# Two narrow attentions in one block each, and identity products on TensorE at the heads of stages

## What was changed

A product of the identity with itself is added at six places on PE. Its result goes to a bank region that nobody reads. And the class `NarrowLoop` takes the body of `narrow_attention`, engine by engine, so that the projections' block runs it itself behind waits for the operands; the loads for the next stage are issued in that block. In the latent attention four temporary tiles of the projections now lie in the loop's `prob` buffers.

```diff
+    def keep_busy(self, pe, bank, n):
+        for _ in range(n):
+            pe.matmul(bank[:, 0:P], self.ident[:, :], self.ident[:, :], start=True, stop=True)
 # ffn0, ffn1 and experts2, PE:
             for n in range(QUADS):
                 tr.tensor(pe, n)
+                k.keep_busy(pe, k.banks[:, 4, :], 2)
 # experts2, PE, ahead of that loop:
+            k.keep_busy(pe, k.banks[:, 4, :], 10)
 # Experts.tensor, after the up products of unit 1:
+            if self.gated and isinstance(v, int) and v == 0:
+                self.k.keep_busy(pe, self.k.r6, 26)
             pe.wait_ge(self.hidden_ready, v + 1)
 # latent_attention, PE:
                 pe.transpose(k.ps[0][0:L2, 0, D:2 * D], w["kvd"], k.ident[:, :]).then_inc(down_turned, 1)
+                k.keep_busy(pe, k.banks[:, 2, :], 8)
                 pe.wait_ge(downT_ready, 1)
 # attention2 (latent_attention likewise):
+            loop = NarrowLoop(k, ctx, "l2xa", nw, wo, None)
...
                 sp.wait_ge(nw.masks_in, 32)
+                load_next(sp)
...
+                pool.wait_ge(nw.masks_in, 32)
+                pool.wait_ge(k_ready, QUADS)
+                loop.gpsimd(pool)
...
+                pe.wait_ge(q_ready, QUADS)
+                pe.wait_ge(k_ready, QUADS)
+                pe.wait_ge(v_ready, 2 * QUADS)
+                pe.wait_ge(nw.ones_ready, 4)
+                loop.tensor(pe)
...
+                loop.scalar(act)
...
+                dve.wait_ge(biased, QUADS)
+                loop.vector(dve)
-        narrow_attention(k, "l2xa", nw, wo, None, load_next)
 # latent_attention
+            early = [p[:, :, :].rearrange("p h k -> p (h k)") for p in loop.prob]
+            turned_q, turned_k = early[0][:, 0:QUAD], early[0][:, QUAD:2 * QUAD]
+            mask32, unit32 = early[1][:, 0:2 * SEQ], early[1][:, 2 * SEQ:4 * SEQ]
```

More of the change, by code:

```diff
@@ L2582, in values_vector, with __init__ @@
         return dve.tensor_tensor(v, bank.rearrange("p (c n) -> p c n", n=16), mask, ALU.mult)
[L2585 to L2590, removed]
+class NarrowLoop:
+    AHEAD = 2
+    LAST = H // GROUP_HEADS - 1
+    LAST_HEADS = slice(LAST * GROUP_HEADS, H)
+    def __init__(self, k, ctx, tag, nw, wo, mask, residual=None):
+        self.k, self.nw, self.wo, self.mask = k, nw, wo, mask
+        self.base = k.x if residual is None else residual
+        self.scale = 8.0 ** -0.5
@@ L2591, in sb @@
         def sb(name, shape):
-            return ctx.enter_context(nc.sbuf_tensor(f"{tag}_{name}", shape, F32))
+            return ctx.enter_context(k.nc.sbuf_tensor(f"{tag}_{name}", shape, F32))
         def sem(name):
[L2595 to L2641, removed]
-                    for b in range(2):
[L2643 to L2717, removed]
-                    act.copy(probT[:, 4 * a:4 * a + 4, :], T[:, a, :].rearrange("p (c q) -> p c q", q=P)).then_inc(
-                        probT_ready, 1)
-                if t + 1 < TILES:
-                    exp(t + 1)
-                if t >= 1:
-                    copy_headsT(t - 1)
-                if t + AHEAD < TILES:
-                    copy_last(t + AHEAD)
-            copy_headsT(TILES - 1)
@@ L2728, in _ @@
-        @block.vector
-        def _(dve):
-            def softmax(u):
-                scores = S.rearrange("p g (h k) -> p g h k", k=SEQ)
-                tops = top[u % 2][:, :].rearrange("p (g h) -> p g h", h=GROUP_HEADS)
-                dve.wait_ge(scored, u + 1)
-                after(dve, last_shifted, u - 1)
-                dve.tensor_reduce(tops, scores, AX.X, ALU.max).then_inc(top_ready, 1)
-                after(dve, turned, 2 * (u - 1))
-                dve.wait_ge(top_ready, u + 1)
-                dve.tensor_tensor(prob[u % 2][:, :, :].rearrange("p (g h) k -> p g h k", h=GROUP_HEADS)[:, 0:LAST],
-                                  scores[:, 0:LAST],
-                                  tops[:, 0:LAST, :].rearrange("p g (h a) -> p g h a", a=1).to_broadcast(
-                                      [P, LAST, GROUP_HEADS, SEQ]),
-                                  ALU.subtract).then_inc(shifted, 1)
-            def divide(t):
-                dve.wait_ge(weighed, 2 * t + 2)
-                o = O[:, 0:VCOLS].rearrange("p (c n) -> p c n", n=PAIR)
-                r = share[t % 2][:, :].rearrange("p (c a) -> p c a", a=2)
-                dve.reciprocal(r, o[:, :, 16:18]).then_inc(share_ready, 1)
-                dve.wait_ge(share_ready, t + 1)
-                after(dve, heads_turned, t - 1)
-                dve.tensor_tensor(heads[t % 2][:, :].rearrange("p (c a n) -> p c a n", a=2, n=8),
-                                  o[:, :, 0:16].rearrange("p c (a n) -> p c a n", n=8),
-                                  share[t % 2][:, :].rearrange("p (c a o) -> p c a o", a=2, o=1).to_broadcast(
-                                      [P, H // 2, 2, 8]), ALU.mult).then_inc(heads_ready, 1)
-            def update(t):
-                dve.wait_ge(projected, t + 1)
-                dve.tensor_tensor(base[:, t, :], base[:, t, :], projection, ALU.add).then_inc(updated, 1)
-                dve.wait_ge(updated, t + 1)
-                dve.bn_stats(k.stats[:, t, :], base[:, t, :]).then_inc(stats_done, 1)
-            for u in range(AHEAD):
-                softmax(u)
-            for t in range(TILES):
-                if t + AHEAD < TILES:
-                    softmax(t + AHEAD)
-                divide(t)
-                if t >= 1:
-                    update(t - 1)
-            update(TILES - 1)
@@ L2772, in _ @@
-        @block.gpsimd
-        def _(pool):
-            def spread_keys(u):
-                after(pool, scored, u - 1)
-                kt = nw.k[:, u * P:(u + 1) * P].rearrange("p (a n) -> p a n", a=1).to_broadcast(
-                    [P, GROUP_HEADS, P])
-                pool.tensor_tensor(keys[u % 2][:, :, :], kt, spread(nw.own[:, :], P), ALU.mult).then_inc(
-                    keys_ready, 1)
-            def shift_last(u):
-                pool.wait_ge(top_ready, u + 1)
-                pool.wait_ge(last_copied, u + 1)
-                last = prob[u % 2][:, last_heads, :]
-                pool.tensor_tensor(last, last, spread(top[u % 2][:, last_heads], SEQ), ALU.subtract).then_inc(
-                    last_shifted, 1)
-            for u in range(AHEAD):
-                spread_keys(u)
-            for u in range(TILES):
-                if u + AHEAD < TILES:
-                    spread_keys(u + AHEAD)
-                shift_last(u)
+            return Signals.new(k.nc, f"{tag}_{name}")
@@ new lines, in __init__ @@
+        self.keys = [sb(f"keys{i}", [D, GROUP_HEADS, P]) for i in range(2)]
+        self.prob = [sb(f"prob{i}", [P, H, SEQ]) for i in range(2)]
+        self.probT = sb("probT", [P, H // 2, P])
+        self.top = [sb(f"top{i}", [P, H]) for i in range(2)]
+        self.share = [sb(f"share{i}", [P, H]) for i in range(2)]
+        self.heads = [sb(f"heads{i}", [P, D]) for i in range(2)]
+        self.headsT = sb("headsT", [D, P])
+        self.S, self.T = k.banks[:, 0:4, 0:GROUP_HEADS * SEQ], k.ps[2]
@@ new lines, in __init__ @@
+        self.O, self.W = k.r6, k.r7
+        self.turned_heads, self.projection = self.W[:, 0:P], self.W[:, P:P + D]
+        self.keys_ready = sem("keys_ready")
+        self.scored = sem("scored")
+        self.top_ready = sem("top_ready")
+        self.shifted = sem("shifted")
+        self.exp_ready = sem("exp_ready")
+        self.turned = sem("turned")
+        self.probT_ready = sem("probT_ready")
+        self.weighed = sem("weighed")
+        self.share_ready = sem("share_ready")
+        self.heads_ready = sem("heads_ready")
@@ new lines, in __init__, with tensor, scores, turn @@
+        self.heads_turned = sem("heads_turned")
+        self.headsT_ready = sem("headsT_ready")
+        self.projected = sem("projected")
+        self.updated = sem("updated")
+        self.stats_done = sem("stats_done")
+        self.last_copied = sem("last_copied")
+        self.last_shifted = sem("last_shifted")
+    def tensor(self, pe):
+        def scores(u):
+            pe.wait_ge(self.keys_ready, u + 1)
+            after(pe, self.shifted, u)
+            after(pe, self.last_copied, u)
+            if self.mask is not None:
+                unit, bias = self.mask
+                for c in range(2):
+                    first = c * GROUP
+                    for g in range(4):
+                        rows = slice(g * GROUP, (g + 1) * GROUP)
+                        for b in range(2):
+                            out = self.S[b * SEQ:(b + 1) * SEQ, g, :].rearrange("p (h k) -> p h k", k=SEQ)
+                            pe.matmul(out[:, :, first:SEQ], unit[rows, c, :], bias[rows, c, :, first:SEQ],
+                                      start=c == 0, stop=False, skip_group_check=True)
+            for g in range(4):
+                rows = slice(g * GROUP, (g + 1) * GROUP)
+                for b in range(2):
+                    at = u * P + b * SEQ
```

(147 more changed lines are left out.)

## What the kernel has to compute

```python
# layer 2 attention: 16 heads of 8 features, keys and values from ctx (96 features)
q = layernorm(x) @ wq + bq; k = ctx @ wk + bk; v = ctx @ wv + bv
x = x + softmax(q k^T / sqrt(8)) v @ wo + bo
# layer 2 ffn: latent attention on the normalised x, causal, with rotated halves of q and k
y = xn + mla(rmsnorm(xn) * w_ln1)
# then a gated MoE: 7 routed experts, top 2 by sigmoid scores, and a shared one, 128 wide
x = x + y + moe(rmsnorm(y) * w_ln2)
# layer 0 ffn: 8 gated experts of width 352, token c of every item to expert c // 8
# layer 1 ffn: weights made ternary, 128 -> 512 -> 128 with gelu
```

## The kernel as it stood

| what | value |
|---|---|
| median of 3 runs | 1702.62 us (1701.55 to 1705.81) |
| profiled execution, its own time | 1713.97 us |
| its span | 1712.2 us |
| mean granted TensorE clock | 0.936 |
| PE busy | 1528.9 us (89% of the span) |
| DVE busy | 1141.2 us (67%) |
| ACT busy | 843.5 us (49%) |
| POOL busy | 428.8 us (25%) |

### Profiler output for the unedited kernel

How to read it: one execution, slowest core, us unless ns; L and a number is a source line. 1 busy time by engine, 2 the same in 40 slices (tenths; PEclk the granted TensorE clock), 3 DMA queues, 4 the chain that set the end, 5 groups by cost and what they waited for, 6 DMA issues and landing times. The chain is left out here.

```text
span 1712.2 us, 48999 instructions
## 1 busy us (share of the span) xinstructions
PE 1528.9 (89%) x19622; PEld 1188.7 (69%) x19622; DVE 1141.2 (67%) x2634; ACT 843.5 (49%) x1556; POOL 428.8 (25%) x474
## 2 busy tenths in 40 slices
PE   6999999979858459989988996999989999999887
PEld 5677778753327148757755774988867787887776
DVE  4556666665777782459976996777746676777543
ACT  5444444445464544347744774222254454545444
POOL 1212222210003211235434441000012214143344
PEclk9999999999959858989988998999999999999899
DMA  9940000010000000010001000000020000000354
GB/s 278 267 108 2 3 2 2 2 26 0 1 14 2 0 8 0 1 42 3 3 6 46 3 4 1 1 0 0 0 64 2 2 2 15 2 15 22 89 151 122
DMA packets 83362, 56.24 MB, mean 33 GB/s; under 512 B 16353, under 2 KB 76100, under 8 KB 83156
## 3 DMA queue, kind: packets, MB, share of 16 engines
q1 hardware_dynamic: 80516, 47.74, 11.6%
q0 software_dynamic: 2272, 4.27, 0.7%
q10 hardware_dynamic: 368, 1.31, 0.2%
HBM read 31.20 MB, written 22.56 MB: 31 GB/s over the span
## 5 line engine op out<-in xcount | busy, mean ns | idle before, releaser
L1543 PE MATMUL bank<-l2f_xnT,odd 128*128 (+1 forms) x512 | 132.6, 382 | 0.6 <-DVEq L3208 0.6
L1255 POOL TENSOR_TENSOR l0x_prob<-l0x_prob,l0x_share 128x1024 f32<-128x1024 f32 x32 | 60.8, 1900 | 282.4 <-DVE l0x_share L1173 282.4
L873 PE MATMUL bank<-ctxT,even 96*128 96x256 f32 x512 | 127.4, 395 | 2.7 <-PEq L49 2.7
L890 PE MATMUL bank<-even,ctxT 96*64 96x512 f32 x512 | 124.5, 607 | 2.1 <-ACT l0x_q L1055 1.9
L1255 POOL TENSOR_TENSOR l3x_prob<-l3x_prob,l3x_share 128x1024 f32<-128x1024 f32 x32 | 60.8, 1900 | 243.9 <-DVE l3x_share L1173 243.9
L1570 ACT ACTIVATE l2f_silu<-bank 128x256 f32<-128x256 f32 x128 | 49.0, 383 | 129.3 <-PE bank L1543 129.3
L873 PEld LDWEIGHTS bank<-ctxT,even 96*128 96x128 f32 x512 | 97.0, 200 | 17.2 <-issue 3.2
L1543 PEld LDWEIGHTS bank<-l2f_xnT,odd 128*128 128x128 f32 x512 | 88.3, 192 | 7.5 <-DVEq L3208 0.8
L1558 PEld LDWEIGHTS bank<-odd,l2f_hidden 128*128 128x128 f32 x512 | 76.0, 193 | 20.2 <-DVE l2f_hidden L1589 12.8
L1558 PE MATMUL bank<-odd,l2f_hidden 128*128 128x128 f32 x512 | 80.4, 281 | 8.6 <-DVE l2f_hidden L1589 8.6
L1169 DVE TENSOR_REDUCE l0x_total<-l0x_prob 128x16 f32<-128x1024 f32 x32 | 39.0, 1220 | 64.7 <-ACT l0x_prob L1064 64.7
(11 more groups left out here) (483 smaller groups left out, 3998.7 us busy)
## 6 DMA issues: line engine op xcount, KB each, us to landing
expert_rows<-blank SPq DMA_DIRECT2D x8, 2178.0 KB, 21.8
l3x_q<-in_L_ffn_W SPq DMA_DIRECT2D x39, 256.0 KB, 2.9
odd<-in_L_ffn_w SPq DMA_DIRECT2D x2, 1408.0 KB, 10.6
l3x_keys<-expert_rows SPq DMA_DIRECT2D x39, 66.0 KB, 2.4
odd<-in_L_ffn_W SPq DMA_DIRECT2D x10, 256.0 KB, 4.2
x<-in_x SPq DMA_DIRECT2D x4, 512.0 KB, 6.7
spare<-in_ctx SPq DMA_DIRECT2D x4, 384.0 KB, 9.2
even<-in_L_xattn_Wo SPq DMA_DIRECT2D x8, 128.0 KB, 5.2
```

Source lines behind the costliest of these rows:

```text
L873: last = pe.matmul(ring[bank][:, e * GT:(e + 1) * GT], wk[:, p * P:(p + 1) * P], k.ctxT[0:C, g * GT:(g + 1) * GT], start=True, stop=True)
L890: last = pe.matmul(ring[b][r * SEQ:(r + 1) * SEQ, :], k.ctxT[0:C, at:at + SEQ], w[:, :, r, :], start=True, stop=True)
L1255: pool.tensor_tensor(a.prob[u % 3][:, :, :], a.prob[u % 3][:, :, :], spread(a.share[u % 2][:, :], SEQ), ALU.mult).then_inc(a.prob_ready, 1)
L1543: last = pe.matmul(out, self.up[:, e, c * P:(c + 1) * P], moving, start=True, stop=True)
```

## Timing with the edit

Change in run time: -0.75%.

| what | before | after |
|---|---|---|
| median of 7 runs | 1703.93 us (1701.55 to 1709.03) | 1693.61 us (1685.57 to 1696.25) |
| ratio, 95% interval | | 0.9925 (0.9904 to 0.9947), which is 12.8 us of 1703.9; the two medians alone are 10.3 us apart (0.9939) |
| profiled execution, its own time | 1713.97 us | 1692.60 us |
| its span | 1712.2 us | 1690.9 us |
| mean granted clock | 0.936 | 0.957 |

A forecast was written before the change was run, and what follows sets the result against it. The prediction saw a chain of stages, with PE idle at the joints and slowed by half clock where it bounds; terms summed to -4.1 us, plus about 1.4 for a loop leaving its fill sooner, giving 1697.1 us, range 1691 to 1702.5.

The forecast's parts named there:

- the chance of a better clock: About 1.4 us of further gain, set aside for the chance that a narrow loop leaves its softmax fill sooner.
- The step that failed: In both narrow loops no higher clock was counted on, since the softmax fill behind the joint stays sparse; no gain entered.
- The joint of the layer-2 attention: Between queries and first scores: keys spread on POOL while queries still run, scores starting at about 748.2 instead of 749.5; -1.35 us.
- The joint of the latent attention: Between POOL's own additions, ending at 923.43, and its keys, begun at 923.76: joining the blocks saves 0.35 us.
- 26 products in the first wait: Gated experts: products costing 6.3 us hide in a 6.47 us wait and keep full clock for the first units; -1.9 us.
- products in the quads: Last ffn (gated experts): quads paced by DVE at nearly the same 0.9 us as four transposes and two products; +0.3 us.
- The ternary ffn: Transposes ahead of its loop: two products a quad fill PE, so the clock rises before the loop; -2.0 us.
- The layer-0 ffn: First ffn's quads at half clock: extra products slow them below DVE's pace before the clock has risen; +1.2 us.
- The latent attention's eight products at its entry: Latent attention: eight identity products may delay and may raise the clock; counted as 0.
- The way to slower: Products meet half clock: 26 take 12.5 us, outlasting their wait by 6; the eight and pairs add 4; 1710 us, slower 0.07.

## Looking back

### Why the prediction was right in its verdict and too small in its sum

**The range and the direction held; the sum did not.** The forecast was 1697.1 us in a range of 1691 to 1702.5, faster by over 0.3% with a chance of a half. Measured were 1693.61 us, ratio 0.9925 with an interval of 0.9904 to 0.9947. The itemised sum was -4.1 us, with 1.4 more for the chance of a better clock, 5.5 in all; the touched stages gave -13.1 and the ratio 12.8. That the time still fell into the range owes to the range's width: more than half of the gain came by a way that the forecast had ruled out, which is luck.

**Main cause of the outcome: identity products in the softmax fill of the two narrow loops keep TensorE at full clock.** The change computes 8 products of the identity behind the first group of scores and 6 behind the second, while PE would wait for the softmax. Put alone into the kernel before, these 28 products gave a ratio of 0.9959 (0.9931 to 0.9987), 7.0 us. Taken alone out of the changed kernel, they cost 7.3 us (ratio 0.9968 instead of 0.9925). Without them the granted clock is 0.50 and 0.69 in the two windows of 10 us that begin some 4 us behind the first scores of the layer-2 loop, with them 1.00; eight transposes take 1.97 us at the former and 1.09 at the latter.

**The step that failed:** "I do not count on a higher clock in either loop, since the softmax fill behind the joint stays sparse." The fill did not stay sparse: the loop's class contains the products, and the prediction overlooked that line of the diff (`self.k.keep_busy(pe, self.W, 8 - 2 * u)` behind `scores(u)` in `NarrowLoop.tensor`; the core of the diff printed ahead lacks it for the same reason). Its argument was sound for a kernel without that line: with joins and no products at all the layer-2 loop fell to half clock as before, and the whole kernel came to 0.9990 (0.9967 to 1.0012). The changed kernel without that one line is the kernel that the forecast had priced. It came to 0.9968 (0.9946 to 0.9990), a gain of 5.5 us, which is the 5.5 forecast, though by other parts: 3.2 us came in the latent attention, where 0.35 was forecast for the joint, and less than forecast in three of the other four stages. What was missed could have been priced from the profile before: a granted clock of 0.55 and 0.59 in two windows of 10 us is (1 - 0.55) x 10 / 0.5 + (1 - 0.59) x 10 / 0.5 = 17.2 us at half clock, and while PE is the bound each such microsecond loses half of itself: an estimate of at most 8.6 us for that loop, of which the products gave back 4.9 in the kernel before and 5.9 in the joined one.

**The joint of the layer-2 attention, forecast -1.35:** measured -1.2 with the joins alone (158.9 to 157.7 us), and -1.3 from the last queries' product to the first scores (3.20 to 1.88 us). Right: keys are spread while queries still run.

**The joint of the latent attention, forecast -0.35:** measured -3.1 with the joins alone (175.1 to 172.0). The gap itself hardly changed, 2.1 us against 2.2; its loop came out of the half clock sooner, after some 7 us instead of 14. The forecast had set 1.4 us aside for the chance that a loop does so. Both joined kernels without products in their loops show it (172.0 and 171.9 us), against one profile of the kernel before; what made the clock return sooner stays open. In the kernel before, the DMA engines were 74% busy with the next stage's loads in the first 10 us of this loop, and 1% in the joined kernels; no run separates the two. The layer-2 loop stayed at half clock for about 17 us both with loads in flight and without.

**The gated experts, forecast -1.9 (26 products in the first wait) and +0.3 (products in the quads):** the stretch gave -1.5. From the first transposes to the router's product it took 7.62 us instead of 8.10, so the extra products in the quads cost nothing and 0.5 was gained. The first units gave back 1.8. But in this profile the two first up-projections ran at half clock, 3.55 us instead of 1.99, so the 26 products began late and outlasted their wait: the hidden values were ready by 1048.35 and PE came to them at 1048.92, and the way from the first up-projection to the first down-projection took 9.31 us instead of 8.46. In two further profiles with the same products, one without the loops' products and one without those of the layer-0 ffn, the up-projections ran at full clock, that way took 8.47 us, and 0.67 us of waiting were left. So that the products hide was right at full clock; with the up-projections at half clock it was wrong by 0.8 us.

**The ternary ffn, forecast -2.0:** measured -2.2. With two products a quad the clock was full from the third quad on, and the loop began at full clock. The stretch was 81.8 us in all three profiles with these products and 84.0 to 84.2 in the three without.

**The layer-0 ffn, forecast +1.2:** measured +1.0 at that head and +2.0 with the layer-1 attention behind it. The mechanism held: at half clock four transposes and two products took 1.7 to 1.8 us a quad where DVE delivers one in 1.0. That part of the change is a loss in its stage, and the one run without it returned the head to 9.15 us.

**The latent attention's eight products at its entry, forecast 0:** 171.9 us with them and 172.0 without, both in joined kernels without products in the loops; 0.1.

**The way to slower, that the products meet the half clock and outlast their waits:** it happened in the layer-0 ffn for 1.0 us and in one of three profiles in the experts' 26 for 0.8, and not in the loops, where the products began while the clock was still full.

The Trainium skill, "TensorE: Matmul & The Clock Gate", Part 1, says that the clock gate has two rates and follows how busy PE has been. The trace agrees: the same 16 records of scores took 0.69 or 1.16 us, at 2.4 or at 1.2 GHz, and which of the two depended on how PE's waits ahead of them were filled.

### What to carry to other kernels

Where a loop's head shows a granted clock near 0.5 behind a pipeline fill, put products of a constant into the fill's waits, each set a little shorter than its wait: here 14 of them, 0.25 us each, in waits of 2.5 and, once the clock stays full, 1.9 us. They gave 1.3 to 5.9 us a loop. Begin them while the clock is still full. Where the clock is already half, compare the time of the real work and the products at half clock with the interval at which the feeding engine delivers. In the layer-0 ffn that was 1.7 to 1.8 us against 1.0, and the products delayed real work; in the ternary ffn the interval was 1.9, and they fitted and brought 2.2 us. Read a diff to its last helper: a line of filler inside a moved loop was worth more than the move.

### What the runs showed of the hardware that was not expected

The clock fell although PE was never idle for long at a stretch: with joined blocks the longest wait ahead of the fall was 2.50 us, behind waits of 0.91 and 0.78 with 1.1 and 0.7 us of work between. After it PE needed long to come back: the instructions of the layer-2 loop stayed at half clock until about 762, some 14 us after the last wait over 1 us ended at 748.45, though PE was busy nearly without a break. The loop's work at half clock is what makes the fall expensive, and not the wait.

In the latent loop the same fill, with the same waits of 2.5 and 1.2 us, left half clock after some 7 us in both joined kernels without products in the loops, and after some 14 in the kernel before. So the length of such a stretch is not fixed by the waits alone. The same instructions can also meet either clock: at the head of the layer-2 projections the granted clock was 0.66 over 10 us in the change's profile and 1.00 in that of the kernel without the layer-0 products, which has the same instructions there, and the stage took 152.0 and 149.9 us. A difference of 2 us in one stage between two profiles can be the clock's alone.
